# Late weights loaded in pairs behind the rows of maxima, pair 1's first maxima a step later, and both value halves of pair 0 ahead of the first scores

## The edit

The late weights, loaded at fixed steps before (two at step 3, one at step 7, then one after each conversion), are loaded in pairs at steps 6, 13, 21 and 29, each pair behind the landed row of maxima issued in that step. Pair 1's first max tile moves from step 2 to step 3. Of pair 0's values, half v1 is projected into bank 6 before the loop and half v0 into bank 2, in two parts around a row of maxima; before, v0 was projected there and v1 in step 1. The first scores (step 0), whose unit holds bank 2, wait for the read of v0. GpSimd converts the rest of the value weights at step 6 instead of 3; "scores first" moves from step 1 to 2.

```diff
-FIRST = [(0, "k0"), (0, "q"), (0, "k1"), (1, "k0"), (1, "k1"), (1, "q"), (0, "v0")]
-FIRST_BANK = [2, 3, 6, 7, 2, 3, 6]
-BY_BANK6 = (0, "v1")
-BY_POOL = FIRST[2:]
+FIRST = [(0, "k0"), (0, "q"), (0, "k1"), (1, "k0"), (1, "k1"), (1, "q"), (0, "v1"), (0, "v0")]
+FIRST_BANK = [2, 3, 6, 7, 2, 3, 6, 2]
+BY_POOL = FIRST[2:6] + [(0, "v0")]
 def through_bank7(g):
     if p == 0:
-        return [("proj", 2, "k0"), ("proj", 0, "v1"), ("rows", 0, 1), ("proj", 2, "k1"), ("proj", 2, "q"),
+        return [("proj", 2, "k0"), None, ("rows", 0, 1), ("proj", 2, "k1"), ("proj", 2, "q"),
                 ("proj", 1, "v0"), ("rows", 1, 0), ("proj", 1, "v1")][s]
...
-MAX_DONE = [8, 8, 9, 10, 12, 14, 15, 16]
+MAX_DONE = [8, 8, 8, 10, 12, 14, 15, 16]
 def scores_first(g):
-    return g == 1
+    return g == 2
+LOADS_BEHIND_ROWS = {STEPS - 2: (1, 2), 2 * STEPS - 3: (3, 4), 3 * STEPS - 3: (5, 6), 4 * STEPS - 3: (7, 8)}
...
 def sync_program(sp):
-                if g == 3:
-                    sp.wait_ge(s_wl, 4)
-                    load_late(1)
-                    load_late(2)
-                if g == STEPS - 1:
-                    sp.wait_ge(s_wl, 5)
-                    load_late(3)
-                if g - 2 in LATE_STEP and LATE_STEP[g - 2] + SLOTS_STAGE < LATE:
-                    i = LATE_STEP[g - 2]
-                    sp.wait_ge(s_lwl, i + 1)
-                    load_late(i + SLOTS_STAGE)
+                if g in LOADS_BEHIND_ROWS:
+                    sp.wait_ge(s_row[0], 16 * (use[1] + 1))
+                    for i in LOADS_BEHIND_ROWS[g]:
+                        if i < SLOTS_STAGE:
+                            sp.wait_ge(s_wl, i + 2)
+                        else:
+                            sp.wait_ge(s_lwl, i - SLOTS_STAGE + 1)
+                        load_late(i)
...
 def tensor_program(pe):
             max_tile(3)
             first_projection(6)
             max_tile(4)
+            first_projection(7, range(2))
             rows_of_max(0, 0)
             max_tile(5)
-            pe.wait_ge(*projection_read((1, "q")))
+            first_projection(7, range(2, 4))
...
                 if g == 0:
                     for m in range(NATURAL_MAX, FIRST_MAX):
                         max_tile(m)
+                    pe.wait_ge(*projection_read((1, "q")))
+                    pe.wait_ge(*projection_read((0, "v0")))
                 if g < TOTAL and not scores_first(g):
                     scores(g)
...
 def scalar_program(act):
-            for i in range(6):
+            for i in range(7):
                 projection_high(FIRST[i])
             rows_of_max(0, 0)
-            projection_high(FIRST[6])
+            projection_high(FIRST[7])
             for g in range(TOTAL):
-                if not scores_first(g):
-                    read_bank7(through_bank7(g))
+                read_bank7(through_bank7(g))
...
-                if scores_first(g):
-                    read_bank7(through_bank7(g))
...
 def gpsimd_program(pool):
-                if g == 3:
+                if g == STEPS - 2:
                     weights_high(2)
                     weights_low(2)
...
 def attention_step(g):
                 if use and use[0] == "proj":
                     projection_low(use[1:])
+                    if g == 0:
+                        projection_low((0, "v1"))
```

More of the change, by code:

```diff
@@ L105 @@
     if _u:
-        if _u[1:] != BY_BANK6:
-            USES.append(_u)
+        USES.append(_u)
         if _u[0] == "proj":
@@ L111 @@
 PROJ_AT = {what: i for i, what in enumerate(PROJ)}
-LOW_AT = {what: i for i, what in enumerate(what for what in PROJ if what not in BY_POOL)}
+LOWS = [what for what in PROJ if what not in BY_POOL and what != (0, "v1")]
+LOWS.insert(LOWS.index((2, "k0")) + 1, (0, "v1"))
+LOW_AT = {what: i for i, what in enumerate(LOWS)}
 ROWS_AT = {what[1:]: i for i, what in enumerate(u for u in USES if u[0] == "rows")}
@@ L341, in proj_bank @@
         def proj_bank(i):
-            if PROJ[i] == BY_BANK6:
-                return 6
             return FIRST_BANK[i] if i < len(FIRST) else 7
@@ L443, in sync_program, with project @@
                 sp.wait_ge(s_out[a], 16)
-        def project(pe, what):
+        def project(pe, what, tiles=range(4)):
             i = PROJ_AT[what]
@@ L453, in project @@
             if piece[0] == "v":
-                for t in range(4):
+                for t in tiles:
                     c = slice((4 * int(piece[1]) + t) * P, (4 * int(piece[1]) + t + 1) * P)
@@ L459, in project @@
                     ins = pe.matmul(o, xT_lo[:, c], wh, start=False, stop=True)
+                if tiles[-1] < 3:
+                    return
             else:
@@ L560, in context @@
                         pe.wait_ge(s_one, 1)
-                        pe.wait_ge(*projection_read(BY_BANK6))
                     if pair == 0:
@@ L614, in transpose_x2, with first_projection @@
                 ins.then_inc(s_x2t, 1)
-            def first_projection(i):
+            def first_projection(i, tiles=range(4)):
                 if i == 0:
@@ L621, in first_projection @@
                     pe.wait_ge(s_xTh, 2)
-                if FIRST[i] in ((1, "k0"), (0, "v0")):
+                if FIRST[i] in ((1, "k0"), (0, "v1")):
                     pe.wait_ge(s_wl, 1 if FIRST[i][0] == 1 else 2)
@@ L626, in first_projection @@
                     pe.wait_ge(*projection_read(FIRST[before]))
-                project(pe, FIRST[i])
+                project(pe, FIRST[i], tiles)
             for i in range(3):
@@ L651, in tensor_program @@
                         pe.wait_ge(s_wl, 3 + WHICH[use[2][0]])
[L652 to L655, removed]
+                    pe.wait_ge(*bank7_free(use))
                     project(pe, use[1:])
```

## What the kernel has to compute

```python
def attn(x):                                   # x = layernorm(input), [4, 1024, 128]
    q, k, v = x @ Wq + bq, x @ Wk + bk, x @ Wv + bv        # 16 heads of 64
    attn = softmax(q k^T * 64 ** -0.5)
    y = x + (attn v) @ Wo + bo
    return (y - mean(y)) * rsqrt(var(y) + 1e-3) * gamma + beta

def ffn(x):                                    # 8 experts, top 2
    route = top2_renormalised(softmax(x @ Wr + br))
    h = relu(x @ W1[e] + b1[e]);  out_e = h @ W2[e] + b2[e]
    return sum_e route[e] * out_e

x = x + attn(layernorm(x));  x = x + ffn(layernorm(x))
```

## Baseline

| | |
|---|---|
| time, median of 3 runs (range) | 241.7 us (241.27 to 242.1) |
| profiled execution, its own time | 241.01 us |
| its span on the slowest core (core 1) | 239.5 us |
| spans of the cores | 236.4 to 239.5 us |
| TensorE (PE) busy | 228.9 us (96%) |
| VectorE (DVE) busy | 173.6 us (72%) |
| GpSimd (POOL) busy | 171.0 us (71%) |
| ScalarE (ACT) busy | 147.2 us (61%) |
| late weights: issues, size, median time to landing | 9, 512 KB, 6.1 us |

### Its profile

One profiled execution on the slowest core, in us unless ns is written; L12 is line 12 of the kernel. 1 busy time (PEld: TensorE's weight loads), 2 busy tenths in 40 slices (PEclk: granted clock), 3 DMA queues, 4 the chain that ended last, 5 costly groups with the idle time before them and its releaser, 6 DMA issues.

```text
span 239.5 us, 8446 instructions; the slowest of 8 cores (236.4 to 239.5 us)
## 1 busy us (share of the span) xinstructions
PE 228.9 (96%) x3050; PEld 169.2 (71%) x3050; DVE 173.6 (72%) x314; ACT 147.2 (61%) x223; POOL 171.0 (71%) x137
## 2 busy tenths in 40 slices
PE   6988799899999999999999999999998899999995
PEld 6823367556656755765675666888998798899994
DVE  1889579579788788878878899855557459766433
ACT  2376775576576766766667656667544366677671
POOL 5479899899586876768775879894444465876662
PEclk9999999999999999999999999999999799999999
DMA  4966656846009335231600610000000000000000
GB/s 125 259 199 151 143 125 193 234 100 176 18 14 229 50 90 129 71 90 41 160 3 4 164 38 3 3 3 0 3 3 3 5 1 3 3 0 27 3 0 25
DMA packets 11031, 17.31 MB, mean 72 GB/s; under 512 B 2024, under 2 KB 6128, under 8 KB 10992
## 3 DMA queue, kind: packets, MB, share of 16 engines
q1 hardware_dynamic: 10864, 16.76, 27.4%
q10 hardware_dynamic: 128, 0.02, 0.1%
HBM read 7.06 MB, written 0.26 MB: 31 GB/s over the span
## 4 chain that ended last, share of the span: by engine, by line
PE 84%; SPq 5%; DMA 3%; issue 3%; ACT 2%; DVE 1%; ACTq 0%; POOL 0%; DVEq 0%; POOLq 0%
PE psum L534 10%; PE psum L538 10%; PE psum L500 10%; PE psum L577 6%; PE psum L579 6%; PE psum L575 6%; PE psum L476 3%; PE psum L742 3%; PE psum L743 3%; PE psum L744 3%; PE psum L719 3%; PE psum L718 3%; PE psum L722 3%; DMA q_both<-mrow 3%; PE psum L462 2%
## 5 line engine op out<-in xcount | busy, mean ns | idle before, releaser
L1009 POOL TENSOR_TENSOR probs_lo<-probs 128x1024 f16<-128x1024 f32 x49 | 97.8, 2004 | 37.0 <-ACT probs L869 36.0
L1093 DVE TENSOR_REDUCE mcol<-psum 128x1 f32<-128x1024 f32 x64 | 77.2, 1219 | 13.9 <-PE psum L500 12.2
L869 ACT ACTIVATE probs<-psum 128x1024 f32<-128x1024 f32 x64 | 65.5, 1025 | 29.4 <-PE psum L534 25.8
L575 PE MATMUL psum<-v_ext,probs 128*128 128x65 f16 x512 | 54.5, 194 | 0.0
L577 PE MATMUL psum<-v_ext,probs 128*128 128x64 f16 x512 | 54.4, 196 | 0.0
L579 PE MATMUL psum<-v_ext,probs_lo 128*128 128x65 f16 x512 | 54.2, 192 | 0.0
L575 PEld LDWEIGHTS psum<-v_ext,probs 128*128 128x128 bf16 x512 | 48.2, 98 | 5.8
L577 PEld LDWEIGHTS psum<-v_ext,probs 128*128 128x128 bf16 x512 | 48.1, 98 | 5.6
L579 PEld LDWEIGHTS psum<-v_ext,probs_lo 128*128 128x128 f16 x512 | 48.0, 99 | 0.0
L1027 POOL TENSOR_TENSOR h_lo<-h 128x256 f16<-128x256 f32 x48 | 29.9, 632 | 13.9 <-ACT h L903 12.9
L903 ACT ACTIVATE h<-psum,cols_sb 128x256 f32<-128x256 f32 x64 | 30.0, 475 | 15.6 <-PE psum L722 15.3
(11 more groups left out here) (119 smaller groups left out, 423.8 us busy)
## 6 DMA issues: line engine op xcount, KB each, us to landing
stage<-late SPq DMA_DIRECT2D x9, 512.0 KB, 6.1
k_stack<-k_nat SPq DMA_DIRECT2D x32, 128.0 KB, 2.4
q_both<-q_nat SPq DMA_DIRECT2D x16, 128.0 KB, 2.5
k_one<-k_nat SPq DMA_DIRECT2D x16, 128.0 KB, 2.4
stage<-w_rest SPq DMA_DIRECT2D x3, 384.0 KB, 7.2
q_both<-q_nat SPq DMA_DIRECT2D x16, 64.0 KB, 2.4
xb<-x SPq DMA_DIRECT2D x2, 256.0 KB, 4.2
stage<-w_first SPq DMA_DIRECT2D x3, 128.0 KB, 4.7
```

Of the source, the lines that this page charges most:

```text
L575: pe.matmul(o, ph, v[:, 0:HEAD + 1], start=(kt == 0 and t == 0), stop=False, skip_group_check=True)
L869: nc.scalar.activation(probs[:, g % RING, :], unit_banks(("scores", g)).rearrange("p a b -> p (a b)"), ACT.Exp, scale=SCALE).then_inc(s_ex ...
L1009: nc.gpsimd.tensor_tensor(probs_lo[:, g % RING, :], p, high_half(p), ALU.subtract).then_inc(s_lop, 1)
L1093: nc.vector.reduce_max(mcol[:, pair % 2, h, t:t + 1], unit_banks(("max", m)), AX.XY).then_inc(s_red, 1)
```

## Expected

TensorE was taken as the bound, busy throughout 30 to 40 us. Gains of 1.9 and 0.7 us less 0.6 us gave 2.0 us for this core, taken as 1.7 us: 240.0 us, between 238.8 and 241.7.

## On the chip

Change in run time: -0.35%.

| | before | changed |
|---|---|---|
| time, median of the executions beside each other | 241.55 us | 240.84 us |
| ratio changed / before, 95% interval | | 0.9965 (0.995 to 0.9981) |
| profiled execution, its own time | 241.01 us | 240.86 us |
| its span on the slowest core | 239.5 us (core 1) | 239.2 us (core 4) |
| median core of the profiled execution | 237.85 us | 237.8 us |

The changed kernel is 0.35% faster by the ratio, about 0.85 us (the medians differ by 0.71 us); 1.7 us were forecast. The medians are over 22 executions each. In the two profiled executions the median core takes the same time.

What follows compares the result with a forecast made beforehand.

Steps and rivals of the forecast that it cites:

- The row of maxima at step 8: Row issued at 38.03 lands late behind late weights; with the loads behind it, TensorE's 0.78 us idle goes, worth 0.7 us.
- other cores lack this wait: Only this core was taken to wait for the row before 44.20, so 2.0 us was cut to 1.7 us.
- The first stretch: TensorE from 24.7 us until step 3: 1.24 + 0.8 - 0.15, about 1.9 us less to go through.
- The wait of 1.24 us for pair 1's queries: TensorE's wait until 27.92 before pair 1's first row of maxima; taken one step later, the data has landed.
- the loss of the first scores: First scores would need ScalarE's copy of v0, ending at 23.10, instead of starting at 22.98: 0.1 to 0.2 us lost.
- What is given back by VectorE: VectorE, 8.42 of 10 us busy from 30 to 40, gets pair 1's first tile 0.5 us later: 0.6 us returned.
- The end of the sum: Gains until step 3 and before 44.20, less the give-back, taken as saved time: 2.0 us this core, 1.7 us overall.
- The rival of the prediction: Paired late weights land after their converting step, ScalarE blocks at steps 10 and 16, some 1.5 us each: 242.7 us; slower: 0.10.

## Review

### Why the prediction was right in its direction and gave twice the gain

The change made the kernel 0.35% faster (ratio 0.9965, 0.995 to 0.9981; about 0.85 us of 241.6), and 1.7 us were forecast, a time of 240.0 us where 240.84 us were measured. The main cause of the gain is the placing of the late weights' loads behind the row of maxima: alone it gives 0.9959 (0.994 to 0.9978), and all of the change without it 1.0028 (0.9994 to 1.0061), from which the five latest of twelve executions are left out. The main cause of the missing part lies at step 13, where VectorE's split of the probabilities waits for GpSimd's conversion of the second late block (1.0 us of TensorE's time in the changed kernel), a place that the prediction did not look at.

- **The row of maxima at step 8: right.** The forecast was that TensorE's 0.78 us of idle time go when the loads stand behind the row, worth 0.7 us on this core. Between steps 8 and 9 the median core wins 0.58 us, and no core of the changed kernel waits for that row: it has landed about 1.7 us after its issue, where before the reader on core 1 waited for it until 6.2 us after it. The forecast then took 0.3 us off because other cores lack this wait. That was wrong: five of the eight cores have it (0.27 to 0.94 us). What was undervalued is the tail: with the old loads and the rest of the change one core of the profiled execution waited 2.50 us for the row, and that core set the time.
- **The first stretch: 1.9 us forecast until step 3, 1.11 us measured, 0.14 us left at step 4.** The wait of 1.24 us for pair 1's queries did go, as forecast for its first max tile a step later. But the loss of the first scores, which now wait for the value half v0, was put at 0.1 to 0.2 us and was 0.79 us. It was worked out from a core whose first scores were late anyhow (22.98 us; the median core starts at 22.82 and the earliest at 22.21), and it left out the time from the end of ScalarE's copy to TensorE's start: on core 0 the copy ends at 22.94 and the scores start at 23.30. With the value projections put back the first scores start at 22.82 again, so the loss comes from them; how it divides between ScalarE's copy and the placing of the keys' low half, to which five of eight cores put down the wait, is not shown.
- **What is given back by VectorE: forecast 0.6 us, measured 0.97 us between steps 3 and 4, for another reason.** Two max tiles stand in step 3 where one stood (0.43 us of TensorE, which the forecast named and left out of its sum), and the next projection waits 0.41 us for VectorE's low half. VectorE stood idle 4.01 us before that low half, so its load, by which the 0.6 us were reasoned, did not hold it: it waited for ScalarE's high half, begun at 29.27 us where TensorE had finished that projection at 28.15. Pair 1's first max tile starts 1.6 us later than before at the median, not 0.5 us.
- **The end of the sum: the step that failed.** The prediction added what was won up to step 9 and took it as won at the end. 0.76 us were lost between steps 13 and 14 (3.08 us became 3.84). There VectorE's split of the probabilities cannot run beside GpSimd's conversion of the second late block, and ends 1.08 to 1.09 us after it, whether it starts 1.0 us after the conversion's start (before) or 0.24 us (changed). The conversion ends at 56.15 us before and 56.19 us after: GpSimd has about 30 us of work between the first exponential and that point and idles for only 0.65 us of it, and with the late first scores it starts 0.79 us later. (Its 2.5 us of value weights lie ahead of that point in both kernels, at step 6 instead of 3.) With the block converted at step 12 instead of 10 the changed kernel took 238.85 us (0.9906, 0.9875 to 0.9937), 1.4 us less than the changed kernel by the ratios; the same edit of the kernel before gave 0.998 (0.9952 to 1.0008). So the collision was there before, at 0.37 us, and the change let it grow to 1.14 us. The late first scores have a part in it, but a small one: with the value projections put back step 14 starts 0.32 us earlier than in the changed kernel, and no time is gained (0.9976, 0.9953 to 1.0).
- **The rival of the prediction**, late weights that land after the step that converts them, did not happen: ScalarE waits for no late block in the changed kernel's trace.
- **Median and slowest core.** The step starts of the median core say that nothing was won, and the time says 0.35%. The mean span of the slowest core over the executions is 239.1 us for the changed kernel; for the kernel before, measured beside the experiments, 239.5 us, with median cores of 237.8 and 237.7 us. The gain is in the late cores: the waits on transfers that were removed are those that differ from core to core. The slowest core is also, in 15 of 21 executions, one with a mean granted clock under 0.995 (mean span 238.9 us against 237.6 of the others); in the profiled executions of both kernels such a core is at 0.50 (1.2 GHz) for some 3.4 us at about 187 us. That is not what changed, since a quarter of the cores have it in both kernels. Among the cores whose mean clock is 0.995 or more the spans have a standard deviation of 0.81 us before and 0.45 us in the changed kernel, and the latest of them takes 238.4 and 238.2 us on average; these spans of the kernel before come from the chip on which it took 241.01 us.

GpSimd and VectorE: the Trainium skill, "SBUF — State Buffer", section "SBUF: two separate sides", says that the two engines share a pair of SBUF ports as an exclusive lock, taken by whichever starts first, for its whole instruction, and that a VectorE operation with two SBUF inputs contends with a GpSimd operation that reads SBUF. The traces agree in both directions: the split waited behind the conversion (2.97 instead of 1.22 us on core 4), and where VectorE came first GpSimd's split took 2.34 us instead of 1.89. The reductions, which read PSUM, keep their 1.22 us beside GpSimd's work.

What stays open: the block at step 12 gives 1.4 us in time where the step starts show 1.05. The difference lies within the uncertainty of the ratios, about 0.8 us. A part may be the clock: in the six executions of that kernel 3 of 48 cores had a mean granted clock under 0.995, in those of the changed kernel 41 of 168, and such cores take 1.3 us longer; whether this follows from the kernel was not tried. With the old loads 11 of 616 cores had a mean under 0.99 and with the loads behind the rows none of 480; whether the long waits for the row bring this about is not shown. With the old loads and the rest of the change, the loads also lay differently around the row than before, so that the 2.50 us are not the price of the old placing alone. With the block at step 12 and the loads changed, but maxima and values as before, the kernel took 240.27 us (0.9949, 0.9928 to 0.9969), so that maxima and values are worth 0.43% there; how much comes from the one and how much from the other was not separated. Moving GpSimd's value weights back to step 3 alone was not tried.

### What to carry to other kernels

A gain ahead of an engine that works without a pause lasts only until the first step that hangs on that engine: after adding up what TensorE wins, follow the helpers' work to the first place where their finish, not TensorE's, releases something. Look for two-input SBUF operations of VectorE that take longer than their usual time in the kernel before; here one that took 2.2 us instead of 1.2 marked a collision that an earlier start enlarged. Take waits on transfers from all cores, since the slowest core sets the time, and a wait that differs from core to core can be worth more than its median. Look at the granted clock of the slowest core too, before a late core is put down to the change.

### What was not expected of the hardware

VectorE's split, 1.22 us alone, took 2.97 to 3.00 us on the cores of the changed kernel and 2.20 to 2.23 us on those of the kernel before, beside one GpSimd instruction of 2.12 to 2.14 us, and ended 1.07 to 1.09 us after it in both: it does not slow down in proportion, it waits. An identical 1 KB row transfer, issued with 512 KB loads in flight, held its reader from 0 to 2.50 us on cores of one execution that run the same program; in the changed kernel, whose loads follow it, it had landed about 1.7 us after its issue on every core. TensorE at 1.2 GHz for 3.4 us, on some cores and not on others of the same program, went with spans 1.3 us longer on average.
